# Router scores from per-chunk sums, other orders around chunk 1, and keys in two halves in an AdaLN block with linear attention and a routed expert

## The chip, the cores and the metric

The kernel runs on one NeuronCore of a Trainium2 chip. The metric is the device time of one execution in microseconds (us), the median of several runs. The core has five engines, each with its own instruction queue: TensorE (PE, matmuls into PSUM), VectorE (DVE), ScalarE (ACT), GpSimd (POOL) and SyncE (SP, DMA issues). The engines meet at semaphores that the program waits on and counts up by hand.

## What is computed

Two batches of 2048 tokens of width 256. Each goes through an adaptive layer norm, linear attention with 16 heads and rotary embedding, a residual, a second adaptive layer norm, and a feed-forward expert that is chosen per batch from the mean of the normalised tokens. Cut to what matters:

```python
mod = (silu(c) @ wmod).reshape(B, 6, 1, -1)
sa, ca, ga, sb, cb, gb = ...                       # ga, gb kept away from zero
h = layernorm(x) * (1 + ca) + sa
q, k, v = split_heads(h @ W_qkv)
q, k = rope(q), rope(k)
q_feat, k_feat = elu(q * SCALE) + 1, elu(k) + 1
kv, k_sum = einsum('bhtd,bhtv->bhdv', k_feat, v), k_feat.sum(axis=2)
attn = einsum(q_feat, kv) / max(einsum(q_feat, k_sum), 1e-6)
x = x + ga * (attn @ W_out)
h = layernorm(x) * (1 + cb) + sb
scores = h.mean(axis=1) @ Wr + br                  # (B, 8)
e = argmax(scores)                                 # one expert per batch
x = x + gb * (relu(h @ W1[e] + b1[e]) @ W2[e] + b2[e])
```

## The kernel before

A batch has NC = 4 chunks of 512 tokens, a chunk TPC = 4 tiles of 128 tokens. All of x stays in SBUF (xres). The order on every engine is written out by hand, one Python block for each engine; what an engine does next is fixed, and each step waits at the head of its queue for its semaphores. There is no planner.

The attention loop runs over batches b and chunks c. PE does k_product (keys of the chunk into psK, 128 tokens by 256 in each of 4 tiles), turn(0, b, c+1) (transposes of the normalised next chunk, xhat, into psT or psG), q_product (queries, transposed, into psQ) and kth(b, c-1), the key sums of the chunk before, 16 matmuls into psG. In batch 1 it also does turn(1, 0, c), the transposes of batch 0's second norm, and route_scores(0).

A chunk's keys go this way: DVE multiplies psK by the cosines into tk and by the sines into uk (k_products, L820 and L821, counted in s_km); POOL adds and subtracts the rope halves (k_rope, L440 and L441, s_ko); ACT takes the exponential into uk and the positive part into tk (k_exp, L616 and L617, s_ke); DVE joins them into kf (k_feature, L828, s_kf); PE sums them (kth, L1213, s_G). Queries go the same way (L798/L799, L424/L425, L610/L611, L804), one step later, with tq and uq. Before, chunks 0 to 2 go whole, 1024 columns at a time on DVE and ACT, and chunk 3 in two halves (K_PARTS).

A norm goes through DVE's statistics (L776, L780), POOL's constants of four columns (norm, L396 to L412: add, power, multiply, subtract), ACT's normalise_first (first norm, L568) or normalise (second, L557), PE's turn (L1121), and ACT's modulate (L580, into hfull and hhi; L584, into h2T for the second norm, which writes the sum over the chunk's tokens into hsum[:, k, c] as it goes). POOL's h_low (L419) makes the low part of h for the split products; chunks 0, 1 and 3 of batch 0 (WHOLE) go without.

The router: DVE's route_mean adds the four chunk sums (L835) and scales them by 1/T (L837), PE multiplies by Wr (route_scores, L1154), DVE's route_index adds the bias and finds the largest (L843 to L849), and SP loads that expert's weights. For batch 0 this lies in the middle of batch 1's loop: the mean behind DVE's query products of chunk 2, the scores between PE's key and query product of chunk 3, the index ahead of DVE's key products of chunk 3. For batch 1 it lies in the expert stage, in which PE alternates the hidden layer (L1089 into psT) and the projection over 64 steps.

DVE's gates (L862, two steps of 64x512) turn the gate rows into factors, one batch after chunk 0 and one after chunk 1's query products.

Of the kernel before, what the change touches and what calls it, by code (L numbers as in the profile page):

```python
# [58 lines left out]
K_PARTS = [[slice(0, TPC)]] * (NC - 1) + [[slice(0, TPC // 2), slice(TPC // 2, TPC)]]  # L59
KP = sum(map(len, K_PARTS))  # L60
# [5 lines left out]
def build(nc, x, wqk, wv, wout, wr, br, w1, b1t, w2, b2, c_t, wmod, eye, ropeq, ropek, mask_kv, mask_h, out):  # L66
    with ExitStack() as ctx:
# [20 lines left out]
        hsr = sb("hsr", [P, KD])  # L88
        hmean = sb("hmean", [P, KD])
# [113 lines left out]
        s_hm = sem("hmean_ready")  # L203
# [178 lines left out]
        def _(pool):  # L382
# [54 lines left out]
            def k_rope(b, c):  # L437
                for i, r in enumerate(K_PARTS[c]):
                    pool.wait_ge(s_km, b * KP + c + i + 1)
# [37 lines left out]
            for b in range(B):  # L477

                for c in range(NC):
# [4 lines left out]
                    else:  # L484
                        if b >= 1 and c == 1:
                            norm(1, b - 1, 3)
                        if c + 1 < NC:
                            h_low(b, c + 1)
                        if (b, c) == (0, 1):
                            norm(0, b, 3)  # L490
                        k_rope(b, c)
# [54 lines left out]
        def _(act_e):  # L546
# [14 lines left out]
            def normalise_first(b, c):  # L561

                act_e.wait_ge(s_nmr, 2 * ON_ACT.index((b, c)) + 2)
                if b >= 1:
                    act_e.wait_ge(s_G, (b - 1) * KP + c + len(K_PARTS[c]))
# [6 lines left out]
            def modulate(n, b, c):  # L572
# [9 lines left out]
                else:  # L582
                    for k in range(KD):
# [29 lines left out]
            def k_exp(b, c):  # L613
                for i, r in enumerate(K_PARTS[c]):
                    act_e.wait_ge(s_ko, b * KP + c + i + 1)
# [49 lines left out]
            for b in range(B):  # L665

                for c in range(NC):
# [6 lines left out]
                    if b >= 1 and c == 2:  # L674
                        normalise(b - 1, 3)
                    if c >= 1:
                        q_exp(b, c - 1)
                    if b >= 1 and c == 1:
                        modulate(1, b - 1, 2)
                    if (b, c) == (0, 1):  # L680
                        normalise_first(b, 3)
# [4 lines left out]
                    k_exp(b, c)  # L686
                if b == B - 1:
# [67 lines left out]
        def _(dve):  # L755
# [50 lines left out]
            def k_products(b, c):  # L806
# [4 lines left out]
                if c >= 1:  # L811
                    dve.wait_ge(s_kf, b * KP + c)
                ps = psK[:].rearrange("p a (m n) -> p (a m) n", n=D)
                for r in K_PARTS[c]:
# [8 lines left out]
            def k_feature(b, c):  # L823
                if c >= 2:
                    dve.wait_ge(s_G, b * KP + c - 1)
                for i, r in enumerate(K_PARTS[c]):
                    dve.wait_ge(s_ke, 2 * (b * KP + c + i + 1))
# [644 lines left out]
```

## Time and profile before

| what | value |
|---|---|
| median of 3 runs | 347.72 us (347.64 to 348.44) |
| the profiled execution, its own time | 348.37 us |
| its span in the profile | 346.6 us |
| PE busy | 335.9 us, 97% of the span |
| DVE, ACT, POOL busy | 252.4, 157.4, 172.1 us |
| mean granted clock of PE | 0.994 |

Times in the profile run from the start of the span. The attention of batch 0 takes it to about 62 us (loop) and 90 us (outputs), batch 1's loop from about 83 to 135, its outputs to about 167; the rest is the expert stage. A line of the order of time gives start and duration; merged lines give how many instructions they hold. An instruction's duration reaches a little into the next one's, so that steps are best taken start to start.

### The profile page before, as it was taken

How to read it: one execution, taken by the hardware profiler on the slowest of the kernel's cores; microseconds unless marked ns; L12 is line 12 of the kernel's file. 1: busy time of each engine (PE TensorE's matmuls, PEld its weight loads, DVE VectorE, ACT ScalarE, POOL GpSimd, SP SyncE). 2: the span in 40 equal slices, each digit the busy share in tenths (PEclk: the TensorE clock that was granted, in tenths of full speed). 3: DMA queues.
4: the chain of work that ended last, by engine and by line, in shares of the span. 5: the costliest groups of instructions: out<-in, count | busy, mean ns of one | idle time of the engine just before them, and what ended most of it. 6: DMA issues, size and time to landing. Idle time of an engine off the chain costs nothing.

```text
span 346.6 us, 5211 instructions
## 1 busy us (share of the span) xinstructions
PE 335.9 (97%) x1938; PEld 282.1 (81%) x1938; DVE 252.4 (73%) x422; ACT 157.4 (45%) x274; POOL 172.1 (50%) x181
## 2 busy tenths in 40 slices
PE   8999899999999979999999999999999999999996
PEld 4767677789788958788999898888888888888895
DVE  4599897698686776778896744738998587494752
ACT  1565845465898855235496422233443222222220
POOL 2449686289885973478994103007993220020200
PEclk9999999999999989999999999999999999999999
DMA  7992000000000024000000063100101001010011
GB/s 264 381 358 72 0 2 0 1 3 2 1 0 2 0 90 169 0 3 0 2 0 3 0 203 117 62 0 0 61 2 61 3 0 61 2 61 0 2 61 61
DMA packets 14890, 18.27 MB, mean 53 GB/s; under 512 B 1554, under 2 KB 12946, under 8 KB 14866
## 3 DMA queue, kind: packets, MB, share of 16 engines
q1 hardware_dynamic: 14066, 16.90, 14.6%
q10 hardware_dynamic: 800, 1.05, 0.9%
q8 instruction: 15, 0.25, 0.3%
q14 instruction: 9, 0.07, 0.1%
HBM read 13.76 MB, written 4.19 MB: 52 GB/s over the span
## 4 chain that ended last, share of the span: by engine, by line
PE 74%; POOL 8%; ACT 6%; DVE 5%; DMA 3%; issue 2%; SPq 1%; ACTq 0%; DVEq 0%; POOLq 0%
PE psT L1089 26%; PE psK L1089 7%; PE psG L1213 6%; PE psQ L1089 5%; PE psG L1305 4%; PE psK L1305 3%; PE psQ L1305 3%; DMA xres<-x 3%; PE psG L1307 2%; POOL qs L434 2%; PE psG L1265 2%; PE psQ L1265 2%; PE psK L1307 2%; PE psQ L1307 2%; PE psK L1243 2%
## 5 line engine op out<-in xcount | busy, mean ns | idle before, releaser
L659 ACT ACTIVATE act<-psT,b1c 128x512 f32<-128x512 f32 x64 | 43.8, 687 | 99.5 <-PE psT L1089 85.5
L467 POOL TENSOR_TENSOR xres<-xres,gb_b 128x1024 f32<-128x1024 f32 x8 | 20.3, 2534 | 100.4 <-PE psK L1307 39.5
L920 DVE CAST a_late<-act 128x512 fp32r<-128x512 f32 x32 | 25.4, 793 | 23.7 <-ACT act L659 23.7
L1089 PE MATMUL psT<-h2hi_even,w1split 128*128 128x512 f32 x128 | 35.9, 401 | 0.0
L1089 PE MATMUL psT<-h2hi_odd,w1split 128*128 128x512 f32 x128 | 35.2, 396 | 0.0
L1213 PE MATMUL psG<-xhat,kf 128*128 128x259 f32 x128 | 29.2, 382 | 1.3 <-DVE kf L828 0.9
L920 DVE CAST a<-act 128x512 fp32r<-128x512 f32 x32 | 17.6, 550 | 17.5 <-ACT act L659 17.3
L1213 PEld LDWEIGHTS psG<-xhat,kf 128*128 128x128 f32 x128 | 24.0, 189 | 6.7 <-issue 1.7
L922 DVE TENSOR_TENSOR a_late<-act,a_late 128x512 fp32r<-128x512 f32 x32 | 25.9, 810 | 1.1
L922 DVE TENSOR_TENSOR a<-act,a 128x512 fp32r<-128x512 f32 x32 | 24.8, 775 | 1.1
L1089 PEld LDWEIGHTS psT<-h2hi_even,w1split 128*128 128x128 f32 x128 | 22.0, 188 | 4.3 <-issue 0.4
L776 DVE BATCH_NORM_STATS2 stats<-xres 128x6 f32<-128x256 f32 x64 | 22.4, 411 | 3.8 <-DMA xres<-x 3.8
L1089 PEld LDWEIGHTS psT<-h2hi_odd,w1split 128*128 128x128 f32 x128 | 21.8, 188 | 3.8
L424 POOL TENSOR_TENSOR tq<-tq,uq 128x512 f32<-128x512 f32 x8 | 12.5, 1567 | 18.1 <-DVE uq L799 18.1
L446 POOL TENSOR_TENSOR w1split<-rawcat,w1split 128x256 fp32r<-128x256 f32 x16 | 16.4, 1035 | 7.2 <-ACT w1split L643 7.2
L1089 PE MATMUL psT<-h2lo_even,w1split 128*128 128x512 f32 x64 | 19.9, 391 | 0.0
L1089 PE MATMUL psT<-h2lo_odd,w1split 128*128 128x512 f32 x64 | 19.8, 391 | 0.0
L568 ACT ACTIVATE xhat<-xres,nmr,rstd 128x256 f32<-128x256 f32 x28 | 14.5, 592 | 6.2 <-POOL nmr L404 6.2
L828 DVE SCALAR_TENSOR_TENSOR kf<-uk,tk 128x1024 f32<-128x1024 f32 (+1 forms) x10 | 11.7, 1170 | 7.7 <-ACT tk L617 7.7
L434 POOL TENSOR_TENSOR qs<-qf,tk 128x1024 f32<-128x1024 f32 x5 | 12.2, 2432 | 9.5 <-ACT tk L626 9.5
L804 DVE SCALAR_TENSOR_TENSOR qf<-uq,tq 128x1024 f32<-128x1024 f32 x8 | 12.7, 1588 | 5.1 <-ACT tq L611 5.1
L456 POOL TENSOR_TENSOR w2split<-rawcat,w2split 128x256 fp32r<-128x256 f32 x16 | 15.3, 965 | 0.0
(194 smaller groups left out, 852.0 us busy)
## 6 DMA issues: line engine op xcount, KB each, us to landing
rawcat<-w SPq DMA_DIRECT2D x4, 1024.0 KB, 7.3
xres<-x SPq DMA_DIRECT2D x7, 512.0 KB, 9.2
out<-xres SPq DMA_DIRECT2D x7, 512.0 KB, 2.9
rq<-ropeq SPq DMA_DIRECT2D x4, 512.0 KB, 9.9
rawcat<-wmod SPq DMA_DIRECT2D x1, 768.0 KB, 8.1
xres<-x ACTq DMA_DIRECT2D x1, 512.0 KB, 3.8
rawcat<-wmod SPq DMA_DIRECT2D x1, 512.0 KB, 5.4
h2T<-wqk ACTq DMA_DIRECT2D x1, 512.0 KB, 6.5
```

The source lines that it names most:

```text
L434: pool.tensor_tensor(qs[c % 2][:], qf[:, :, toks(c)], rwide[c % 2].unsqueeze(1).to_broadcast([P, 2, CH]), ALU.mult).then_inc(s_qs, 1)
L446: pool.tensor_tensor(w1split[:, f, 1, :, :], w1raw[:, :, at], w1split[:, f, 0, :, :].bitcast(F32), ALU.subtract).then_inc(s_w1, 1)
L456: pool.tensor_tensor(w2lo[:, f, :], w2raw[:, f, :], w2hi[:, f, :].bitcast(F32), ALU.subtract).then_inc(s_w2, 1)
L467: pool.tensor_tensor(v, v, gb_b2[:].unsqueeze(1).to_broadcast([P, TPC, D]), ALU.add).then_inc(s_xb, 1)
L659: act_e.activation(act[t % 2][:], psT[:, t % 2, :], ACT.Relu, bias=b1c[:, b, f:f + 1]).then_inc(s_act, 1)
L776: last = dve.bn_stats(stats[:, i, r, :], xres[:, b, TPC * c + r, :])
L920: dve.tensor_copy(ahi[t % RING], act[t % 2][:]).then_inc(s_ahi, 1)
L922: dve.tensor_tensor(alo[t % RING], act[t % 2][:], ahi[t % RING].bitcast(F32), ALU.subtract).then_inc(s_a, 1)
L1089: mm = pe.matmul(ps, lhs[k][a], rhs[k][r], start=first and j == 0, stop=last and j == len(passes) - 1, skip_group_check=shared)
L1213: mm = pe.matmul(psG[:, f, 0:D + 3], kf[c % 2][:, r, f * P:(f + 1) * P], xhat[c][:, r, :], start=(c == 0 and r == 0), stop=(c == NC - 1 an ...
L1305: pe.matmul(ps, ahi[t % RING][:, at], w2split[:, f, :, :].rearrange("p a n -> p (a n)"), start=(f == 0), stop=False, skip_group_check=True)
L1307: mm = pe.matmul(ps[:, 0:D], alo[t % RING][:, at], w2hi[:, f, :], start=False, stop=(f == NF - 1), skip_group_check=True)
```

## The change

Three things. The router: PE multiplies each of the four chunk sums by Wr itself and adds them up in PSUM (8 products for 2); DVE's sum and scaling go, the factor 1/T joins the bias step, and DVE takes the index right behind the query products of chunk 2, ahead of the key feature of chunk 2. ACT's first modulation of batch 1's second norm waits for batch 0's scores, since it writes hsum again. The orders around chunk 1: in batch 0, POOL does the key rope of chunk 1 ahead of the norm constants of chunk 3; ACT does the key exponential of chunk 1, then the normalisation of chunk 3, then the query exponential of chunk 1; PE does the transposes of chunk 3 behind the query product of chunk 2 instead of ahead of it. In batch 1, ACT does the normalisation of batch 0's chunk 3 (second norm) one chunk earlier, behind the query exponential of chunk 0. And K_PARTS: every chunk's keys go in two halves of two tiles each; the counts of all waits follow (KN = 2 for each chunk, KP = 8 for each batch).

```diff
-K_PARTS = [[slice(0, TPC)]] * (NC - 1) + [[slice(0, TPC // 2), slice(TPC // 2, TPC)]]
-KP = sum(map(len, K_PARTS))
+K_PARTS = [slice(0, TPC // 2), slice(TPC // 2, TPC)]
+KN = len(K_PARTS)
+KP = NC * KN
...
@@ POOL
+                        k_rope(b, c)
                         if (b, c) == (0, 1):
                             norm(0, b, 3)
-                        k_rope(b, c)
...
@@ ACT
             def modulate(n, b, c):
...
                 else:
+                    if b >= 1 and c == 0:
+                        act_e.wait_ge(s_rt, b)
...
                     if b >= 1 and c == 1:
                         normalise(b - 1, 2)
-                    if b >= 1 and c == 2:
-                        normalise(b - 1, 3)
-                    if c >= 1:
+                    if c >= 1 and (b, c) != (0, 2):
                         q_exp(b, c - 1)
                     if b >= 1 and c == 1:
+                        normalise(b - 1, 3)
                         modulate(1, b - 1, 2)
-                    if (b, c) == (0, 1):
-                        normalise_first(b, 3)
                     if b >= 1 and c == 2:
                         modulate(1, b - 1, 3)
...
                     k_exp(b, c)
+                    if (b, c) == (0, 1):
+                        normalise_first(b, 3)
+                        q_exp(b, c)
...
@@ DVE
             def k_feature(b, c):
                 if c >= 2:
-                    dve.wait_ge(s_G, b * KP + c - 1)
-                for i, r in enumerate(K_PARTS[c]):
-                    dve.wait_ge(s_ke, 2 * (b * KP + c + i + 1))
+                    dve.wait_ge(s_G, b * KP + (c - 1) * KN)
+                for i, r in enumerate(K_PARTS):
+                    dve.wait_ge(s_ke, 2 * (b * KP + c * KN + i + 1))
...
-            def route_mean(b):
-
-                dve.wait_ge(s_hT[1], b * NC + NC)
-                dve.tensor_reduce(hsr[:], hsum[:], AX.X, ALU.add).then_inc(s_hsr, 1)
-                dve.wait_ge(s_hsr, 3 * b + 1)
-                dve.tensor_scalar(hmean[:], hsr[:], 1.0 / T, None, ALU.mult).then_inc(s_hm, 1)
-
             def route_index(b):
...
-                dve.tensor_tensor(score[:], route_ps(b)[0:1, 0, 0:E], br_sb[:], ALU.add).then_inc(s_hsr, 1)
+                dve.scalar_tensor_tensor(score[:], route_ps(b)[0:1, 0, 0:E], 1.0 / T, br_sb[:], ALU.mult,
+                                         ALU.add).then_inc(s_hsr, 1)
...
-                    if c == NC - 1 and b >= 1:
-                        route_index(b - 1)
...
                     if c == 2 and b >= 1:
-                        route_mean(b - 1)
+                        route_index(b - 1)
...
@@ PE
             def route_scores(b):
-                pe.wait_ge(s_hm, b + 1)
+                pe.wait_ge(s_hT[1], b * NC + NC)
...
                 for k in range(KD):
-                    mm = pe.matmul(route_ps(b)[0:1, 0, 0:E], hmean[:, k:k + 1], wr_sb[:, k, :],
-                                   start=(k == 0), stop=(k == KD - 1))
+                    for c in range(NC):
+                        mm = pe.matmul(route_ps(b)[0:1, 0, 0:E], hsum[:, k, c:c + 1], wr_sb[:, k, :],
+                                       start=(k == 0 and c == 0), stop=(k == KD - 1 and c == NC - 1))
...
                         k_product(b, c)
-                        if c + 1 < NC:
+                        if c + 1 < NC and (b, c) != (0, 2):
                             turn(0, b, c + 1)
...
                     q_product(b, c)
+                    if (b, c) == (0, 2):
+                        turn(0, b, c + 1)
```

The same loop over two halves replaces the old one in k_rope, k_exp, k_products and kth.

## Rows read from the trace of the kernel before

**Rows 1.** Page, busy time by engine, and PE's granted clock in 40 slices.

```profile
PE 335.9 (97%) x1938; PEld 282.1 (81%) x1938; DVE 252.4 (73%) x422; ACT 157.4 (45%) x274; POOL 172.1 (50%) x181
...
PEclk9999999999999989999999999999999999999999
```

**Rows 2.** Who made PE wait: total us, times, longest.

```profile
PE psT L1154 <- DVE hmean L837: 2.1, 1, 2.1
```

**Rows 3.** Stretches by engine: length, busy times, granted clock, DMA share, GB/s.

```profile
121.60:123.80 2.20, 0.06 (x2) 0.01 (x2) 2.17 (x4) 1.47 (x2) 1.36 (x2) 1.00 0.00 0
123.80:126.70 2.90, 2.90 (x11) 2.28 (x12) 2.83 (x8) 0.67 (x1) 2.25 (x2) 0.50 0.00 0
```

**Rows 4.** PE in order of time, batch 1: start, duration, idle before in brackets.

```profile
102.87 3.74 PE L1213 MATMUL psG<-xhat,kf 128*128 128x259 f32 x16 [0.32 <-ACT hhi L580]
...
111.32 0.73 PE L1089 MATMUL psQ<-hhi,wqk_hi 128*128 128x512 f32 x2
...
114.23 3.67 PE L1213 MATMUL psG<-xhat,kf 128*128 128x259 f32 x16
...
123.79 0.25 PE L1154 MATMUL psT<-wr_sb,hmean 128*1 128x8 f32 x4 [2.14 <-DVE hmean L837]
123.97 1.22 PE L1089 MATMUL psQ<-hhi,wqk_hi 128*128 128x512 f32 x2
...
128.33 7.17 PE L1213 MATMUL psG<-xhat,kf 128*128 128x259 f32 x32
135.14 1.28 PE L1089 MATMUL psT<-h2hi_even,w1split 128*128 128x512 f32 x4
...
195.95 0.24 PE L1154 MATMUL psG<-wr_sb,hmean 128*1 128x8 f32 x4
```

**Rows 5.** ACT, DVE and POOL in order of time, ahead of the router's scores.

```profile
107.58 0.78 ACT L584 ACTIVATE h2T<-psT,modcol 128x512 f32<-128x512 f32 x1 [1.12 <-PE psT L1121]
...
118.87 0.78 ACT L584 ACTIVATE h2T<-psT,modcol 128x512 f32<-128x512 f32 x1 [0.90 <-PE psT L1121]
...
118.00 1.87 DVE L804 SCALAR_TENSOR_TENSOR qf<-uq,tq 128x1024 f32<-128x1024 f32 x1 [1.64 <-ACT tq L611]
...
122.47 1.27 DVE L837 TENSOR_SCALAR hmean<-hsr 128x2 f32<-128x2 f32 x1
123.65 1.21 DVE L828 SCALAR_TENSOR_TENSOR kf<-uk,tk 128x1024 f32<-128x1024 f32 x1
...
122.44 1.27 POOL L424 TENSOR_TENSOR tq<-tq,uq 128x512 f32<-128x512 f32 x1 [1.41 <-DVE uq L799]
```

**Rows 6.** DVE, POOL, ACT and PE in order of time, batch 0 around chunk 1.

```profile
31.30 1.34 DVE L804 SCALAR_TENSOR_TENSOR qf<-uq,tq 128x1024 f32<-128x1024 f32 x1 [0.47 <-ACT tq L611]
...
31.52 1.19 POOL L396 TENSOR_TENSOR vare<-mv,consts 128x4 f32<-128x4 f32 x1
...
34.40 2.08 ACT L568 ACTIVATE xhat<-xres,nmr,rstd 128x256 f32<-128x256 f32 x4 [3.13 <-POOL nmr L404]
...
36.53 1.09 PE L1121 MATMUL psT<-ident,xhat 128*128 128x128 f32 x8 [0.67 <-ACT xhat L568]
...
41.38 3.77 PE L1213 MATMUL psG<-xhat,kf 128*128 128x259 f32 x16 [0.95 <-DVE kf L828]
```

**Rows 7.** DVE, POOL and ACT in order of time, halves of batch 1's chunk 3.

```profile
125.31 0.66 DVE L820 TENSOR_TENSOR tk<-psK,rk 128x512 f32<-128x512 f32 x1
125.90 0.67 DVE L821 TENSOR_TENSOR uk<-psK,rk 128x512 f32<-128x512 f32 x1
...
126.65 0.74 POOL L440 TENSOR_TENSOR tk<-tk,uk 128x256 f32<-128x256 f32 x1 [0.65 <-DVE uk L821]
127.34 0.74 POOL L441 TENSOR_TENSOR tk<-tk,uk 128x256 f32<-128x256 f32 x1
...
129.55 0.61 ACT L616 ACTIVATE uk<-tk 128x512 f32<-128x512 f32 x1
130.07 0.61 ACT L617 ACTIVATE tk<-tk 128x512 f32<-128x512 f32 x1
```

More of the change, by code:

```diff
@@ L87, in build @@
         hsum = sb("hsum", [P, KD, NC])
-        hsr = sb("hsr", [P, KD])
-        hmean = sb("hmean", [P, KD])
         score = sb("score", [1, E])
@@ L202, in build @@
         s_hsr = sem("route_chain")
-        s_hm = sem("hmean_ready")
         s_rt = sem("route_scores_in_psum")
@@ L437, in k_rope @@
             def k_rope(b, c):
-                for i, r in enumerate(K_PARTS[c]):
-                    pool.wait_ge(s_km, b * KP + c + i + 1)
+                for i, r in enumerate(K_PARTS):
+                    pool.wait_ge(s_km, b * KP + c * KN + i + 1)
                     pool.tensor_tensor(tk[:, r, 0, :], tk[:, r, 0, :], uk[:, r, 1, :], ALU.subtract)
@@ L564, in normalise_first @@
                 if b >= 1:
-                    act_e.wait_ge(s_G, (b - 1) * KP + c + len(K_PARTS[c]))
+                    act_e.wait_ge(s_G, (b - 1) * KP + (c + 1) * KN)
                 act_e.wait_ge(s_xh[0], b * NC + c)
@@ L613, in k_exp @@
             def k_exp(b, c):
-                for i, r in enumerate(K_PARTS[c]):
-                    act_e.wait_ge(s_ko, b * KP + c + i + 1)
+                for i, r in enumerate(K_PARTS):
+                    act_e.wait_ge(s_ko, b * KP + c * KN + i + 1)
                     act_e.activation(uk[:, r, :, :], tk[:, r, :, :], ACT.Exp).then_inc(s_ke, 1)
@@ L811, in k_products @@
                 if c >= 1:
-                    dve.wait_ge(s_kf, b * KP + c)
+                    dve.wait_ge(s_kf, b * KP + c * KN)
                 ps = psK[:].rearrange("p a (m n) -> p (a m) n", n=D)
-                for r in K_PARTS[c]:
+                for r in K_PARTS:
                     n = (r.stop - r.start) * 2
@@ L824, in k_feature @@
                 if c >= 2:
-                    dve.wait_ge(s_G, b * KP + c - 1)
-                for i, r in enumerate(K_PARTS[c]):
-                    dve.wait_ge(s_ke, 2 * (b * KP + c + i + 1))
+                    dve.wait_ge(s_G, b * KP + (c - 1) * KN)
+                for i, r in enumerate(K_PARTS):
+                    dve.wait_ge(s_ke, 2 * (b * KP + c * KN + i + 1))
                     dve.scalar_tensor_tensor(kf[c % 2][:, r, :], uk[:, r, :, :].rearrange("p t a n -> p t (a n)"), 1.0,
@@ L842, in route_index @@
                 dve.wait_ge(s_const[CWR], 32)
-                dve.tensor_tensor(score[:], route_ps(b)[0:1, 0, 0:E], br_sb[:], ALU.add).then_inc(s_hsr, 1)
-                dve.wait_ge(s_hsr, 3 * b + 2)
+                dve.scalar_tensor_tensor(score[:], route_ps(b)[0:1, 0, 0:E], 1.0 / T, br_sb[:], ALU.mult,
+                                         ALU.add).then_inc(s_hsr, 1)
+                dve.wait_ge(s_hsr, 2 * b + 1)
                 dve.max(top8[:], score[:]).then_inc(s_hsr, 1)
-                dve.wait_ge(s_hsr, 3 * b + 3)
+                dve.wait_ge(s_hsr, 2 * b + 2)
                 if b >= 1:
@@ L1065, in _ @@
                     gated_b2(0)
-                if t == TURN2[NC - 1] + 1:
-                    route_mean(B - 1)
                 if t == TURN2[NC - 1] + 3:
@@ L1163, in k_product @@
                     if c >= 1:
-                        pe.wait_ge(s_km, b * KP + c)
+                        pe.wait_ge(s_km, b * KP + c * KN)
                     for r in range(TPC):
@@ L1174, in k_product @@
                 if c >= 1:
-                    pe.wait_ge(s_km, b * KP + c)
+                    pe.wait_ge(s_km, b * KP + c * KN)
                 elif b >= 1:
@@ L1207, in kth @@
             def kth(b, c):
-                for i, part in enumerate(K_PARTS[c]):
-                    pe.wait_ge(s_kf, b * KP + c + i + 1)
+                for i, part in enumerate(K_PARTS):
+                    pe.wait_ge(s_kf, b * KP + c * KN + i + 1)
                     for r in range(part.start, part.stop):
```

## The prediction, made before the result was known

> **What bounds the kernel now.** I read the shares of the page first: TensorE (PE) is busy for 97% of the span and its clock row is full almost throughout [rows 1]. So only PE's own gaps, and stretches at the lower clock, can be won; 422 DVE and 181 POOL instructions have slack on average, and their average says nothing. Then I read who made PE wait. The longest wait that the change touches is the router's in batch 0: its score matmuls (L1154) waited 2.1 us for the mean from DVE [rows 2]. The stretches show what followed: for 2.2 us PE is as good as idle, and for the next 2.9 us the granted clock is 0.50, that is 1.2 instead of 2.4 GHz [rows 3]. In order of time: the query product of chunk 2 begins at 111.32 and the key sums behind it at 114.23, so a query product takes 2.9 at full clock; the one behind the router begins at 123.97 and its key sums at 128.33, so it takes 4.36 [rows 4]. The gap (2.14) and the slow clock (about 1.5) together are some 3.6 us. Why was the mean late? Not the data: ScalarE's last modulation with its sums starts at 118.87 and takes 1.6. DVE was late: it did the query feature at 118.00 (after waiting for ScalarE), two rope products, the sum, and then a 128x2 scaling that took 1.27 where nothing else ran on it; POOL's 512-wide rope step began at 122.44 and took the same 1.27 [rows 5]. The two shut each other out.
>
> The same page shows the other two gaps at stake, in batch 0: 0.67 ahead of the transposes of chunk 3 (36.53) and 0.95 ahead of the key sums of chunk 1 (41.38) [rows 6]. The others that the change touches are smaller, as the 0.32 ahead of the key sums at 102.87 [rows 4].
>
> **The router.** Removed: the wait on DVE's mean, the sum and the scaling (2 DVE instructions per batch). Added: PE does 16 instead of 4 instructions per batch. Four took from 123.79 to 123.97, so 0.045 each [rows 4]; 12 more are 0.54. For batch 0 this lies in the stretch summed below; for batch 1 it sits at 195.95 in the expert stage, in a stream of PE that shows no wait before it [rows 4], so **+0.54** in full (bounds 0.4 and 0.8: the same matmuls closer packed, or each delayed by its own weight load). The new wait of ScalarE's modulation in batch 1 for the scores of batch 0 costs nothing: those are there some 50 us before. Moving the argmax ahead of chunk 2's key feature makes DVE wait for PE instead: behind it on DVE are the key feature of chunk 2 and the rope products of chunk 3, and PE's key sums wait for both.
>
> **Batch 1, walked with the new order.** Halved key steps cost about: DVE 0.60 per half product (125.31 to 125.90), POOL 0.69, ScalarE 0.52, each start to start [rows 7]; four halves are 2.4, 2.8 and 2.1, some 0.15 to 0.3 more than two whole ones (a whole POOL step took 1.27 [rows 5], a whole DVE feature 1.21). On ScalarE this delays the modulation that PE awaits at 102.87 (now with 0.32 of wait [rows 4]) by 0.14; the cover elsewhere is PE's own work. ScalarE's normalisation for chunk 3 (2.0) moves from ahead of the query exponent of chunk 1 to ahead of the modulation at 107.58, where ScalarE stood idle for 1.12 [rows 5]: there it delays the next steps by about 0.9, which the transposes at PE (done with at 110.35) still cover by 0.4, and it is gone from the path to the router. So PE ends the key product of chunk 3 at about 121.6 as before; ScalarE's last modulation has then been done for over 1 us (it starts right after the transposes, as at 118.87) and the scores run at once: 121.6 + 16 x 0.045 = 122.3. The query product needs DVE's products of chunk 2. In the trace the feature ahead of them began at 118.00, when ScalarE's query exponent let it; with the 2.0 of normalisation gone and 0.9 added ahead, ScalarE lets it go at about 116.9, DVE runs it from 117.2, behind POOL's subtraction, to 118.4, and the products to 120.7: in time. It runs at full clock: 122.3 + 2.9 = 125.2. Key sums of chunk 2: DVE has waited in the argmax until 122.3; with 0.5 for it (124.86, the end of the whole feature in [rows 5], to 125.31 in [rows 7]) it is free at 122.85, then shut out by POOL (its key rope from 118.4 takes 2.76, two query rope steps 2.5) to 123.6, and two half features end at 124.8: in time. 6.8 for both chunks' sums (128.33 to 135.14) makes 3.4 each, so PE is through chunk 2's at 128.6. Chunk 3's first half: DVE products 124.8 + 1.2 = 126.0, POOL 1.4, ScalarE 1.05, DVE 0.6 with some 0.15 of hand-overs: 129.2. PE waits about 0.6; the second half (some 130.5) is needed at 130.9. End: 129.2 + 3.4 = 132.6 to 132.8, where the trace has 135.14. **Gain 2.4**; without the last wait 3.1, and with the first half 0.8 later 1.5. What follows moves with it: the expert's load starts from the argmax, which ends 2.5 earlier (122.85 for 125.3). Late next is the feature of chunk 3.
>
> **Batch 0, walked with the new order.** Here the change swaps two PE waits. The transposes of chunk 3 stand behind the query product of chunk 2 now, and POOL does the key rope of chunk 1 ahead of the normalisation constants of chunk 3. In the trace POOL's 2.37 step ends at 31.52, and DVE's query feature, issued at 31.30, takes 1.34 for a step that is 1.13 elsewhere; POOL's 4-column addition, issued at 31.52, takes 1.19 [rows 6]. One ends where the other may start. The Trainium skill says the same as a rule (SBUF — State Buffer, Who interferes with whom): a DVE instruction with two SBUF inputs and a GpSimd instruction that reads SBUF exclude each other for the whole instruction, and whichever issued first goes first. It speaks against halves: each of the added boundaries is a place to be overtaken. By it POOL's query rope step, issued before DVE's second half feature of chunk 0, gets between the halves, DVE is later at the gates, and the sum is the one taken below, +0.2; if DVE kept the port, its gates and features would come ahead of the constants, the upper bound below, +1.0. The trace agrees with the rule where it shows both issues (31.30 and 31.52).
>
> From the rows: POOL is free at 31.5, shut out by the query feature until 32.65; four half rope steps 2.76, 35.4; the constants took 1.76 (32.64, the end of 31.30 + 1.34, to ScalarE's start at 34.40), 37.2; two DVE gate steps of 0.6 (half-width, as the products) get between, 38.3; ScalarE's normalisation 2.0, **40.4**. PE meanwhile has done chunk 2's key product and, since it needs DVE's query products of chunk 1 (35.0, or 35.7 where DVE's half feature has waited for a POOL step), its query product by 38.1 to 38.6. So PE now waits some 1.8 (to 2.3) at the transposes (behind which stand chunk 1's key sums and the second modulation columns), ends them 0.9 later at 41.3 and starts the key sums where it did at 41.38. Behind them, the shift matmul needs the modulation of chunk 3, which ScalarE now does after the query exponent of chunk 1: 0.2 late. Sum for batch 0: **+0.2**. Bounds: no DVE step gets between, -0.9; both half features of chunk 1 and the gates get between, xhat at 41.5 and +1.0. I take the middle, since in the trace the gates and the feature of chunk 1 stood in each other's way with POOL just as often. The other halves of batch 0 are hidden: chunk 0's feature has 2 us until its sums, chunk 2's 4.
>
> **Sum.** -2.4 + 0.54 + 0.2 = -1.65. Profiled execution: span 346.6, time 348.37, 0.65 above the median of 347.72. 348.37 - 1.65 = 346.7 on its own scale, 346.1 on that of the medians.
>
> **Rivals.** (1) *The clock falls in batch 0.* PE's new gap there is 1.8, and is all in one place; the old gaps, 0.67 and 0.95, were apart and the clock stayed at 1.00, while after 2.14 it was 0.50 [rows 3]. If it falls, chunk 1's sums and what follows lose what the router's gap lost, 1.5: -0.1, that is 347.6. For it: 1.8 is nearer to 2.14. Against it: matmuls stand thick before and after.
> (2) *Slower: chunk 3's normalisation comes too late.* Place: POOL's queue between the key rope and the constants. Each DVE step that gets in costs 0.6, a whole feature 1.13. If the transposes start at 42.1, the sums of chunk 1 start at 43.0 (+1.6), the gap is 3.5 and the clock falls (+1.5): -2.4 + 0.54 + 1.6 + 1.5 = +1.3, 349.0. It decides from a start of the transposes after 41.9 on.
> (3) *Better.* DVE's gates end before POOL reaches the constants; xhat(0,3) at 39.4, -0.9 for +0.2, and PE is not kept waiting by chunk 3's feature (-0.6): -3.4, or 344.4.
> (4) *The halves do nothing*: the port serialises them, so that both of chunk 2's features end as a whole one would. That is in the walk already; the time would be the forecast's.
>
> **How the numbers follow.** Forecast with (4) 0.47, rival (1) 0.24, (2) 0.15, (3) 0.14. What a measurement of this kernel can tell from no change is about 0.3%, 1.04 us. The forecast's own bounds (1.5 to 3.1 for batch 1, -0.9 to +1.0 for batch 0) put a fifth of it within that; rival (1) is within it but for small tails. So faster 0.53, same 0.31, slower 0.16. Range: below 344.6 half of (3), above 348.6 most of (2): 344.6 to 348.6.
>
> **What would show it.** Right: no wait of the scores' matmuls, clock 1.00 behind them, 16 instructions in about 0.7, the argmax near 122.8; PE's longest new wait at the transposes of batch 0's chunk 3, at 1.8, with the key sums of chunk 1 starting within 1 us of 41.4; the key sums of batch 1 ending at about 132.7. Wrong: a granted clock of 0.50 behind the transposes (rival 1), their start after 41.9 (rival 2), a wait of over 1 us ahead of chunk 3's key sums in batch 1, or DVE standing in the argmax for much longer than 1.5 us.

## The result and the profile after

The changed kernel takes 346.35 us in the median of 5 runs against 348.24 for the kernel before, beside it; the ratio is 0.9953 with a 95% interval of 0.9939 to 0.9966, which is 1.64 us less. The forecast was 1.65 less. The medians lie 1.89 apart, and the span of the profiled execution is 344.5 us, 2.1 below the 346.6 of before. So the sum came out, but partly by luck: batch 0 came 0.9 better than forecast, batch 1 0.65 worse and the second router 0.25 better. The experiments below are mostly about these terms.

In most executions of the kernel before (33 of the 49 beside the experiments), the clock falls behind the router's gap as in the profile shown (spans of 346.5 to 347.0); in the others it does not (345.7 to 346.8).

The page after, answering to [rows 1]: the one slice of lower clock is gone.

```profile
PE 334.5 (97%) x1962; PEld 281.0 (82%) x1962; DVE 254.7 (74%) x436; ACT 158.2 (46%) x286; POOL 174.3 (51%) x193
...
PEclk9999999999999999999999999999999999999999
```

Who made PE wait in the changed kernel (total, times, longest; the answer to [rows 2]): the router's mean no longer stands there, and chunk 3's key feature does.

```profile
PE psT L1111 <- ACT xhat L566: 1.9, 2, 1.2
...
PE psG L1204 <- DVE kf L828: 1.7, 1, 1.7
PE psQ L1079 <- DVE xres L885: 0.4, 1, 0.4
```

PE of the changed kernel in order of time (start, duration, idle before), answering to [rows 4] and [rows 6]; lines 1111, 1125, 1145 and 1204 are the transposes, the shift matmul, the router's scores and the key sums.

```profile
24.79 1.04 PE L1111 MATMUL psT<-ident,xhat 128*128 128x128 f32 x8
...
39.86 1.09 PE L1111 MATMUL psT<-ident,xhat 128*128 128x128 f32 x8 [1.25 <-ACT xhat L566]
40.79 3.67 PE L1204 MATMUL psG<-xhat,kf 128*128 128x259 f32 x16
44.48 1.03 PE L1125 MATMUL psT<-wv_sb,modcol 128*2 128x256 f32 x4
...
89.95 1.04 PE L1111 MATMUL psT<-ident,h2T 128*128 128x128 f32 x8
...
120.61 0.55 PE L1145 MATMUL psT<-wr_sb,hsum 128*1 128x8 f32 x16
121.09 0.74 PE L1079 MATMUL psQ<-hhi,wqk_hi 128*128 128x512 f32 x2
...
124.00 3.66 PE L1204 MATMUL psG<-xhat,kf 128*128 128x259 f32 x16
129.36 3.77 PE L1204 MATMUL psG<-xhat,kf 128*128 128x259 f32 x16 [1.70 <-DVE kf L828]
132.78 1.28 PE L1079 MATMUL psT<-h2hi_even,w1split 128*128 128x512 f32 x4
...
193.63 0.55 PE L1145 MATMUL psG<-wr_sb,hsum 128*1 128x8 f32 x16
194.10 1.20 PE L1079 MATMUL psT<-h2hi_odd,w1split 128*128 128x512 f32 x4
```

The scores run at once and take 0.48 for 16 instructions (120.61 to 121.09), and the query product behind them 2.91 (121.09 to 124.00) for the 4.36 of before. The new wait of 1.70 stands two steps later.

Four more rows of the kernel before; the first three cut its span at the same events, and the last stands behind the second router's scores (195.95 in [rows 4]):

```profile
24.69 1.04 PE L1121 MATMUL psT<-ident,xhat 128*128 128x128 f32 x8
...
45.09 1.03 PE L1135 MATMUL psT<-wv_sb,modcol 128*2 128x256 f32 x4
...
90.56 1.04 PE L1121 MATMUL psT<-ident,h2T 128*128 128x128 f32 x8
...
196.13 1.19 PE L1089 MATMUL psT<-h2hi_odd,w1split 128*128 128x512 f32 x4
```

With the first hidden product (135.14 in [rows 4], 132.78 after) every run falls into four stretches. A: from batch 0's transposes of chunk 2 to the shift matmul (the orders around chunk 1). B: to the first transposes of the second norm (chunk 3 of batch 0, outputs). C: to the first hidden product (batch 1's loop with the router). D: to the end of the span (with the second router). All in us, from the starts of these instructions in each run's one profile; before, e6, e7 and e10 were caught in an execution with a fall of the clock:

| kernel | A | B | C | D | span |
|---|---|---|---|---|---|
| before | 20.40 | 45.47 | 44.58 | 211.5 | 346.6 |
| changed | 19.69 | 45.47 | 42.83 | 211.7 | 344.5 |
| e1 router only | 20.45 | 45.47 | 43.74 | 211.7 | 346.3 |
| e2 whole keys | 20.04 | 45.47 | 42.84 | 211.8 | 345.2 |
| e3 old orders, batch 0 | 19.06 | 45.91 | 42.85 | 211.7 | 344.6 |
| e4 index late | 19.69 | 45.47 | 42.64 | 211.7 | 344.4 |
| e5 query steps of chunk 2 later | 19.68 | 45.47 | 41.46 | 211.7 | 343.1 |
| e6 norm of chunk 3 late | 19.70 | 45.48 | 44.99 | 211.7 | 346.5 |
| e7 halves only | 19.03 | 45.89 | 44.22 | 211.4 | 345.2 |
| e8 = e3 and e5 | 19.08 | 45.92 | 41.44 | 211.7 | 343.4 |
| e9 = e8, features first | 18.05 | 47.02 | 41.41 | 211.7 | 342.9 |
| e10 chunk 3's constants slower | 22.47 | 45.47 | 42.84 | 211.7 | 347.4 |

So the change took 0.71 in A, 1.75 in C, and gave 0.2 to 0.3 back in D. (What lies before A varies by up to 0.6 from profile to profile, with the arrival of the first loads.)

### The profile page after: what moved, and what is told of

The parts are those of the page before. It is cut to its first block, busy times and chain, and to the rows that moved or that the text cites. A ratio compares the mean times of both kernels' runs of the same rounds, so it can differ in the third digit from the quotient of the medians.

```text
span 344.5 us, 5297 instructions
## 1 busy us (share of the span) xinstructions
PE 334.5 (97%) x1962; PEld 281.0 (82%) x1962; DVE 254.7 (74%) x436; ACT 158.2 (46%) x286; POOL 174.3 (51%) x193
## 4 chain that ended last, share of the span: by engine, by line
PE 74%; POOL 9%; ACT 6%; DVE 5%; DMA 3%; issue 1%; SPq 1%; DVEq 0%; ACTq 0%; POOLq 0%
PE psT L1079 26%; PE psK L1079 7%; PE psG L1204 6%; PE psG L1296 4%; PE psQ L1079 4%; PE psK L1296 3%; PE psQ L1296 3%; DMA xres<-x 3%; PE psG L1298 2%; POOL qs L432 2%; PE psG L1256 2%; PE psQ L1256 2%; PE psK L1298 2%; PE psQ L1298 2%; PE psK L1234 2%
## 5 line engine op out<-in xcount | busy, mean ns | idle before, releaser
L828 DVE SCALAR_TENSOR_TENSOR kf<-uk,tk 128x512 f32<-128x512 f32 x16 | 17.0, 1095 | 4.4 <-ACT tk L617 4.3
L422 POOL TENSOR_TENSOR tq<-tq,uq 128x512 f32<-128x512 f32 x8 | 11.1, 1382 | 16.7 <-DVE uq L799 16.7
L439 POOL TENSOR_TENSOR tk<-tk,uk 128x256 f32<-128x256 f32 x16 | 16.6, 1036 | 0.0
```

Source lines behind the costliest of these rows:

```text
L439: pool.tensor_tensor(tk[:, r, 1, :], tk[:, r, 1, :], uk[:, r, 0, :], ALU.add).then_inc(s_ko, 1)
L828: dve.scalar_tensor_tensor(kf[c % 2][:, r, :], uk[:, r, :, :].rearrange("p t a n -> p t (a n)"), 1.0, tk[:, r, :, :].rearrange("p t a n -> ...
```

## The experiments

**e1, the router alone.**

The router's part of the change on the kernel before; shown are PE's wait and DVE's order.

```diff
-                pe.wait_ge(s_hm, b + 1)
+                pe.wait_ge(s_hT[1], b * NC + NC)
...
-                        route_mean(b - 1)
+                        route_index(b - 1)
```

> The kernel before with the router's part of the change alone (scores from the per-chunk sums, the index ahead of chunk 2's key feature); the keys of chunks 0 to 2 whole and all other orders as before. Theory: the router's gap and the slow clock behind it go, but what is late next is the feature of chunk 3 in batch 1. DVE's query products of chunk 2 still end at 122.3, the argmax follows at 122.9, the feature of chunk 2 gets the port behind POOL at 123.7 and ends at 124.8, and chunk 3's products and feature come only 0.5 us earlier than before; the first half is ready at about 130.7, where PE would want it at 128.6. So a new wait of some 2 us ahead of chunk 3's key sums, which end at about 134.2 (135.14 before), and 0.3 to 0.5 more at the second router: 0.4 to 0.7 us faster than before, 347.6. Rival: the router alone carries the gain, the other parts are ornament: the span is 344.5 to 345 as with the whole change.

Measured: 348.01 against 348.37, ratio 0.9993 (0.9984 to 1.0002), 0.25 us and not told from nothing. C is 0.84 shorter and D 0.25 longer. The gap of 2.14 and the slow clock are gone (granted clock 1.00 from 120 to 135), and PE now waits elsewhere:

```profile
121.88 0.55 PE L1144 MATMUL psT<-wr_sb,hsum 128*1 128x8 f32 x16
122.74 0.74 PE L1078 MATMUL psQ<-hhi,wqk_hi 128*128 128x512 f32 x2 [0.31 <-DVE uq L798]
...
131.15 3.77 PE L1203 MATMUL psG<-xhat,kf 128*128 128x259 f32 x16 [1.84 <-DVE kf L827]
```

The 3.6 us that the router seemed to cost were not there to be had: the slow clock had lain over a wait for chunk 3's feature that comes to light without it. The kernel before shows how near that wait was:

```profile
130.79 0.69 DVE L828 SCALAR_TENSOR_TENSOR kf<-uk,tk 128x512 f32<-128x512 f32 x1 [3.02 <-ACT tk L617]
```

This is chunk 3's first half feature, done at about 131.5. PE, slowed, came to it at about 131.7 (128.33 and half of the 6.8 to 135.14), so only some 0.3 us were left. The theory's form holds and the rival falls. The size depends on what is compared: in the profiled stretches it is 0.84 less 0.25, that is 0.6, within the 0.4 to 0.7 expected; the ratio's 0.25 also counts the executions of the kernel before in which the clock did not fall.

**e2, the keys of chunks 0 to 2 whole again.**

```diff
-K_PARTS = [slice(0, TPC // 2), slice(TPC // 2, TPC)]
+K_PARTS = [[slice(0, TPC)]] * (NC - 1) + [[slice(0, TPC // 2), slice(TPC // 2, TPC)]]
```

> The changed kernel with the keys of chunks 0 to 2 whole again (chunk 3 in halves as before); router and new orders kept. Theory: the halves are worth little by themselves. In batch 0 the rope, the constants and the normalisation of chunk 3 end at most 0.3 later, in batch 1 the feature of chunk 2 ends with the port at about 124.5 either way. Span 344.5 to 345.0 and ratio to the kernel before 0.995 to 0.997. Rival: the halves carry the gain of batch 0 and half of batch 1's: span 345.8 or more.

Measured: ratio 0.9954 (0.9940 to 0.9967). The profiled span is 345.2, above the expected range; the other four executions have 344.7 to 344.8. C is 42.84, that of the changed kernel: beside the new order the halves gain nothing in batch 1. In A they are worth 0.35. With the new orders the halves bring hardly anything, as the theory had it; but see e3, e6 and e7.

**e3, batch 0's old orders around chunk 1.**

```diff
@@ POOL
-                        k_rope(b, c)
                         if (b, c) == (0, 1):
                             norm(0, b, 3)
+                        k_rope(b, c)
...
@@ ACT
-                    if c >= 1 and (b, c) != (0, 2):
+                    if c >= 1:
                         q_exp(b, c - 1)
+                    if (b, c) == (0, 1):
+                        normalise_first(b, 3)
...
                     k_exp(b, c)
-                    if (b, c) == (0, 1):
-                        normalise_first(b, 3)
-                        q_exp(b, c)
@@ PE
-                        if c + 1 < NC and (b, c) != (0, 2):
+                        if c + 1 < NC:
                             turn(0, b, c + 1)
...
-                    if (b, c) == (0, 2):
-                        turn(0, b, c + 1)
```

> The changed kernel with the orders of batch 0 around chunk 1 as before (constants of chunk 3 ahead of chunk 1's key rope on POOL, normalisation of chunk 3 ahead of the key exponent on ScalarE, transposes of chunk 3 ahead of chunk 2's query product on PE); router, halves and batch 1's order kept. Theory: the changed kernel's shift matmul begins at 44.48 instead of 45.09, and that 0.6 is owed to these orders: with the old ones PE waits again at the transposes (about 0.6) and at chunk 1's key sums (about 0.9), and the span is 345.1. Rival: it is owed to the halves, which let chunk 1's feature end earlier in either order: span 344.5 or less.

Measured: ratio 0.9941 (0.9927 to 0.9954), no worse than the whole change. A is 19.06, 0.63 shorter than with the new orders; B is 0.44 longer. My theory falls: the 0.6 of batch 0 is not owed to the orders. With halves, the new orders cost 0.6 in A, and 0.2 when B is counted in.

**e4, the argmax behind chunk 2's feature.**

```diff
-                    if c == 2 and b >= 1:
-                        route_index(b - 1)
...
+                    if c == NC - 1 and b >= 1:
+                        route_index(b - 1)
```

> The changed kernel with the argmax put back behind chunk 2's key feature, just ahead of chunk 3's key products on DVE. It asks what makes PE wait 1.70 us ahead of chunk 3's key sums. Theory: DVE loses little in the argmax (0.39 of waiting, 0.55 of work) and 1.5 to POOL's port, since the two half features take 2.69 for 1.2; without the argmax ahead the features begin 0.9 earlier, the products of chunk 3 0.6 earlier, but ScalarE's query exponent and h2 step stand ahead of the key exponent, so that chunk 3's feature gains 0.2 at most; and the expert's weights come 2 us later, so that the first hidden product, at 132.78 in the changed kernel, would wait for them. Span 344.4 to 344.9. Rival: DVE's standing in the argmax is what costs, and the wait of 1.70 falls to below 0.8: span 343.6.

Measured: ratio 0.9940 (0.9926 to 0.9954); C is 0.19 shorter, the wait 1.46 instead of 1.70. DVE standing in the argmax makes 0.24 of that wait and not the rest. The later expert weights, which I feared, did not make PE wait: the first hidden product follows the key sums as in the changed kernel (3.41 behind their start, for 3.42).

**e5, chunk 2's query steps behind chunk 3's keys.**

```diff
@@ POOL, behind chunk 3's key rope and two w1_low
-                    if (b, c) != (B - 1, NC - 1):
+                        q_rope(b, c - 1)
+                    if (b, c) not in ((B - 1, NC - 2), (B - 1, NC - 1)):
                         q_rope(b, c)
...
@@ ACT
-                    if c >= 1 and (b, c) != (0, 2):
+                    if c >= 1 and (b, c) not in ((0, 2), (B - 1, NC - 1)):
                         q_exp(b, c - 1)
...
@@ ACT, behind the copy of the turned key sums
+                else:
+                    q_exp(b, NC - 2)
...
@@ DVE
-                    if c >= 1:
+                    if c >= 1 and (b, c) != (B - 1, NC - 1):
                         q_feature(b, c - 1)
...
@@ DVE, behind den_scale(b, 1)
+                    q_feature(b, NC - 2)
```

> The changed kernel with one thing moved in batch 1: the query rope of chunk 2 (POOL), its exponent (ScalarE) and its feature (DVE) go behind the keys of chunk 3, POOL's behind the first two low weight parts, ScalarE's behind the copy of the turned key sums, DVE's behind the second reciprocal. It asks whether the wait of 1.70 us ahead of chunk 3's key sums is made by chunk 2's query steps, which hold POOL's port against chunk 2's key feature (two halves take 2.69 us for 1.2) and stand ahead of the key exponent on ScalarE. Theory: yes; the feature of chunk 2 ends at about 122.95 instead of 124.42, the rope products of chunk 3 at 125.5 instead of 126.95, chunk 3's first half is ready at 127.5 and PE waits less than 0.3; the key sums end near 131.1 instead of 132.78 and the span is 342.8 to 343.3, if the postponed steps find room in the stretch that follows. Rival: the wait goes elsewhere, to the first hidden product (weights, low parts) or to the denominators, which wait for the postponed feature: span 344.3 or more.

Measured: 345.03, ratio 0.9903 (0.9888 to 0.9917), span 343.1; C is 1.37 shorter than in the changed kernel. DVE and POOL in order of time, first the changed kernel:

```profile
121.73 2.69 DVE L828 SCALAR_TENSOR_TENSOR kf<-uk,tk 128x512 f32<-128x512 f32 x2
124.55 0.69 DVE L820 TENSOR_TENSOR tk<-psK,rk 128x512 f32<-128x512 f32 x1
...
128.62 0.69 DVE L828 SCALAR_TENSOR_TENSOR kf<-uk,tk 128x512 f32<-128x512 f32 x1 [1.58 <-ACT tk L617]
...
120.89 1.28 POOL L422 TENSOR_TENSOR tq<-tq,uq 128x512 f32<-128x512 f32 x1 [0.57 <-DVE uq L799]
122.13 1.73 POOL L423 TENSOR_TENSOR tq<-tq,uq 128x512 f32<-128x512 f32 x1
```

and then e5, with PE's wait:

```profile
121.78 1.26 DVE L831 SCALAR_TENSOR_TENSOR kf<-uk,tk 128x512 f32<-128x512 f32 x2
123.17 0.69 DVE L823 TENSOR_TENSOR tk<-psK,rk 128x512 f32<-128x512 f32 x1
...
127.24 0.69 DVE L831 SCALAR_TENSOR_TENSOR kf<-uk,tk 128x512 f32<-128x512 f32 x1 [1.58 <-ACT tk L618]
...
127.99 3.77 PE L1208 MATMUL psG<-xhat,kf 128*128 128x259 f32 x16 [0.27 <-DVE kf L831]
```

The same two half features, begun at the same time, take 1.26 instead of 2.69 once POOL's query rope is out of the way. Everything behind them is 1.38 earlier, and PE's wait falls from 1.70 to 0.27. The edit also moves ScalarE's exponential and DVE's query feature, but the whole gain arises at this pair: 1.43 there, and 1.38 at each step behind it. So chunk 2's query rope on POOL made the wait; that is shown.

The Trainium skill's rule (SBUF — State Buffer, Who interferes with whom) is that a DVE instruction with two SBUF inputs and a GpSimd instruction that reads SBUF exclude each other for the whole instruction. The trace agrees: in the changed kernel the two halves take 0.99 and 1.77, and they end some 0.55 behind the ends of POOL's two steps (122.17 and 123.86).

**e6, batch 0's last normalisation back in its old place.**

```diff
+                    if b >= 1 and c == 2:
+                        normalise(b - 1, 3)
                     if c >= 1 and (b, c) != (0, 2):
                         q_exp(b, c - 1)
                     if b >= 1 and c == 1:
-                        normalise(b - 1, 3)
                         modulate(1, b - 1, 2)
```

> The changed kernel with batch 0's last normalisation of the second norm put back where it was on ScalarE (one chunk later, ahead of chunk 1's query exponent). The router alone gained 0.84 us between the transposes at 90 and the first hidden product, the whole change 1.75, the change without halves 1.74. Theory: the missing 0.9 is this one order. With the old place the query exponent of chunk 1 ends about 2 later, DVE's query products of chunk 2 at about 121.7 instead of 120.7, PE's query product waits some 0.3 to 0.5 for them, the argmax and the feature come later with them; that stretch takes 43.7 instead of 42.8, and the span is 345.4. Rival: the halves do in batch 1 what the order does (either is enough): span 344.5 to 344.8.

Measured: ratio 0.9982 (0.9965 to 0.9999) over 12 runs of two kinds: six with spans of 344.9 to 345.1, and six with 346.5 to 347.4 in which the mean clock is 0.993 or 0.994. The profile is one of these; the stretches are those of PE's wait and of the key sums behind it (length, busy times of PE, PEld, DVE, ACT and POOL, granted clock, DMA share, GB/s):

```profile
127.80:129.75 1.95, 0.01 (x1) 0.00 (x1) 0.69 (x1) 1.73 (x4) 1.29 (x2) 1.00 1.08 366
129.75:133.00 3.25, 3.25 (x10) 2.64 (x11) 2.70 (x3) 1.13 (x3) 2.35 (x2) 0.70 0.21 65
```

Of the order itself, 0.5 us is shown (spans of 345.0 for 344.5 without the fall, and in the profile chunk 3's key sums begin 39.89 into C, for 39.41): the 0.9 that I ascribed to it was too much. The halves do the other 0.4 where the old order stands, so that the rival was half right. But the old order lengthens the wait from 1.70 to 1.94, and there the clock falls in half of the executions. In the changed kernel it stays:

```profile
127.60:129.40 1.80, 0.10 (x2) 0.04 (x1) 0.69 (x1) 1.58 (x4) 1.10 (x2) 1.00 1.09 369
129.40:132.70 3.30, 3.30 (x15) 2.88 (x16) 2.78 (x3) 1.10 (x3) 2.43 (x2) 1.00 0.35 110
```

**e7, the halves alone on the kernel before.**

```diff
-K_PARTS = [[slice(0, TPC)]] * (NC - 1) + [[slice(0, TPC // 2), slice(TPC // 2, TPC)]]
+K_PARTS = [slice(0, TPC // 2), slice(TPC // 2, TPC)]
```

> The kernel before with the keys in halves alone; router and orders as before. With the old orders of batch 0 and the rest of the change, the stretch from chunk 2's transposes to the shift matmul took 19.06 us, with the change as it is 19.69, before 20.40. Theory: the halves are what gains in batch 0 (1.3), and the new orders there take 0.6 of it away; some 0.4 is given back at chunk 3's key sums. In batch 1 the router's wait stays (2.1 us, with the fall of the clock behind it). Span 345.5 to 345.9. Rival: the halves need the other parts, and the span stays at 346.4 or more.

Measured: 347.03, ratio 0.9958 (0.9944 to 0.9971), span 345.2, a little below the theory's 345.5. By the ratio this one part does nearly what the whole change does; in the profiled spans it is 1.4 of the 2.1. The router's gap is still there (1.99), and the mean clock is at 0.994 or 0.995 in 4 of the 5 executions. POOL, DVE, ACT and PE in order of time show how, against [rows 6]:

```profile
31.07 0.20 POOL L397 TENSOR_TENSOR vare<-mv,consts 128x4 f32<-128x4 f32 x1
...
32.44 0.49 POOL L403 TENSOR_TENSOR mrs<-mv,rstd 128x4 f32<-128x4 f32 x1
...
31.66 1.22 DVE L805 SCALAR_TENSOR_TENSOR qf<-uq,tq 128x1024 f32<-128x1024 f32 x1
...
33.25 2.08 ACT L569 ACTIVATE xhat<-xres,nmr,rstd 128x256 f32<-128x256 f32 x4 [2.44 <-POOL nmr L405]
...
35.39 1.09 PE L1122 MATMUL psT<-ident,xhat 128*128 128x128 f32 x8
40.01 3.77 PE L1214 MATMUL psG<-xhat,kf 128*128 128x259 f32 x16 [0.71 <-DVE kf L829]
```

In the kernel before, DVE's query feature was issued at 31.30, ahead of POOL's constants for chunk 3, and the first of these took 1.19. With halves DVE comes to it at 31.66, the constants are ahead, and the same step takes 0.20; the normalisation starts 1.15 earlier and PE does not wait for it. Of the 1.15, POOL's earlier arrival is 0.45 (31.07 for 31.52), and the order of issue between the two engines is 0.7: 0.99 less at the first constant, 0.29 more at the third (0.49 for 0.20).

**e8, e3 and e5 together** (batch 0's old orders, batch 1's late query steps).

Shown are ScalarE's lines, in which the two edits meet; the others are those of e3 and e5.

```diff
-                    if c >= 1 and (b, c) != (0, 2):
+                    if c >= 1 and (b, c) != (B - 1, NC - 1):
                         q_exp(b, c - 1)
+                    if (b, c) == (0, 1):
+                        normalise_first(b, 3)
```

> Both at once: the changed kernel with batch 0's old orders around chunk 1, and with chunk 2's query steps of batch 1 behind chunk 3's keys. Theory: the two lie in different batches and add up; from batch 0's old orders 0 to 0.2 (1.3 gained up to the shift matmul, 0.4 given back at chunk 3's key sums), from the query steps 1.2 to 1.7: span 342.7 to 343.3. Rival: the wait returns at another place in either: span 344.3 or more.

Measured: 344.77, ratio 0.9895 (0.9881 to 0.9910). The profiled execution has a span of 343.4, with 1.3 us of waiting for a load at the start, and the other three have 342.8 to 342.9, as expected; the stretches are e3's A and B and e5's C, so the two add up, and the sum is 0.2 better than e5, within the intervals.

**e9, e8 with DVE's features ahead of the gates and of chunk 2's query feature in batch 0.**

```diff
@@ chunk 1: the second gates behind wout_g
-                    if c == 1 and b == 0:
-                        gates(1)
...
+                        if b == 0:
+                            gates(1)
...
@@ chunk 3
-                    if c >= 1 and (b, c) != (B - 1, NC - 1):
-                        q_feature(b, c - 1)
                     if (b, c) == (0, NC - 1):
                         k_feature(b, c)
+                    if c >= 1 and (b, c) != (B - 1, NC - 1):
+                        q_feature(b, c - 1)
```

> The kernel with batch 0's old orders and chunk 2's late query steps in batch 1, and two more steps of DVE moved in batch 0: the second gates behind chunk 1's key feature instead of ahead of it, and chunk 2's query feature behind chunk 3's key feature instead of ahead of it. In the kernel it starts from, the gates took 2.85 us for 1.2 and chunk 1's feature 2.27 for 1.2, in turn with POOL's rope steps, and PE waited 0.72; the query feature of chunk 2 held POOL's rope of chunk 3's second half for 1.2, and PE waited 0.18. Theory: with the features first neither wait is left, 0.7 to 0.9 less, span 341.9 to 342.3 (from 342.9 in its executions without a fall of the clock). Rival: it is POOL's query rope and not the gates that keeps the feature from the port, and what stands late next takes most of it: span 342.6 or more.

Measured: 344.84, ratio 0.9898 (0.9883 to 0.9912): nothing beyond e8. Against e8, A is 1.03 shorter, as hoped, and B 1.10 longer. PE in order of time:

```profile
39.16 3.67 PE L1207 MATMUL psG<-xhat,kf 128*128 128x259 f32 x16
...
56.60 3.77 PE L1207 MATMUL psG<-xhat,kf 128*128 128x259 f32 x16 [0.45 <-DVE kf L830]
...
61.86 0.66 PE L1364 MATMUL psK<-ident,tk 128*128 128x128 f32 x4 [0.62 <-DVE tk L1004]
```

The wait at chunk 1 is gone (39.16 has none) and stands at chunk 3's feature and at DVE's copy of the key sums. A and B together are 65.87 before, 65.16 in the changed kernel, and 64.97, 64.92, 65.00 and 65.07 in e3, e7, e8 and e9: past 0.9 gained, batch 0 gives back behind chunk 1 what it is given there. What sets that floor I have not isolated; that DVE and POOL steps wait for each other is likely, but not shown.

**e10, one more POOL step ahead of batch 0's offsets of chunk 3.**

```diff
+                        if (b, c) == (0, 3):
+                            pool.tensor_tensor(spare[:], vare[:, i, :], consts[:, 1, :], ALU.pow)
                         pool.tensor_tensor(mrs[:, i, :], mv[:, i, :, 0], rstd[:, i, :], ALU.mult).then_inc(s_nmr, 1)
```

> The changed kernel with one more step of 1.0 us on POOL (a power of four columns into a spare tile, used by nobody) ahead of the offsets of batch 0's chunk 3. It lengthens PE's wait at chunk 3's transposes from 1.25 us to about 2.2, where the granted clock stayed at 1.00 behind 1.25, and was 0.50 behind the router's 2.14 in the kernel before. First theory: behind a gap this long the clock falls here too, in some or all executions; a fall costs 1.5, so that the span goes from 344.5 by 1.0 to 345.5 without a fall and to 347.0 with one. Rival: as the query product ahead of the gap and the key sums behind it keep PE thick, the clock stays, and only the 1.0 is lost: 345.5 in every execution. Either way, a loss below 0.6 would show that something behind the transposes has slack that I don't know of.

Measured: median 349.05, ratio 1.0002 (0.9988 to 1.0017) over 12 runs, again of two kinds: five with spans of 345.5 to 345.9 and seven with 347.2 to 347.4. The profile is of the second kind; first the added step and PE, then the stretches:

```profile
36.45 1.43 POOL L402 TENSOR_TENSOR spare<-vare,consts 128x4 f32<-128x4 f32 x1
...
41.17 1.64 PE L1114 MATMUL psT<-ident,xhat 128*128 128x128 f32 x8 [2.45 <-ACT xhat L569]
42.61 4.83 PE L1207 MATMUL psG<-xhat,kf 128*128 128x259 f32 x16
```

```profile
38.00:41.00 3.00, 0.72 (x4) 0.23 (x2) 3.00 (x6) 1.97 (x4) 2.92 (x4) 1.00 0.01 3
41.00:44.00 3.00, 2.83 (x12) 2.55 (x13) 0.81 (x2) 2.63 (x4) 3.00 (x5) 0.59 0.00 0
44.00:47.00 3.00, 3.00 (x13) 2.54 (x12) 2.87 (x3) 2.90 (x6) 0.19 (x1) 0.84 0.00 0
```

The step takes 1.43 and not 1.0, and PE's wait grows by 1.20, from 1.25 to 2.45. The clock falls in 7 of 12 executions, and the fall costs 1.6 more. One small step on POOL thus takes back the whole gain of the change. The first theory holds.

## Why the prediction was right in its sum and wrong in its terms

| term | predicted | measured |
|---|---|---|
| batch 0 (A and B) | +0.2 | -0.71 |
| batch 1 (C) | -2.4 | -1.75 |
| second router (D) | +0.54 | +0.29 |
| sum | -1.65 | -2.1 in the span, -1.64 by the ratio |

Batch 0 and batch 1 lie within the bounds that the prediction gave them, the second router just below its own. Of its signs of being wrong one came: a wait of over 1 us ahead of chunk 3's key sums.

**The router.** The step was right: the scores follow the key product at once, the clock stays at 1.00, the query product takes 2.91. Its price was too high: 16 instructions take 0.48 and not 0.72. The prediction charged each added one with a quarter of what four take (0.045), but the 12 added ones took 0.30, which is 0.025 each. So the second router costs 0.29 (0.47 from 193.63 to 194.10, for the 0.18 of before), just below the lower bound of 0.4.

**Batch 1.** Right: the feature of chunk 3 is late next, DVE hardly stands in the argmax (0.39), the normalisation on ScalarE is hidden in its new place (PE shows no wait between 102.26 and 129.36). The term that failed is "PE waits about 0.6": it was 1.70, and so PE's longest new wait, which the prediction had put in batch 0. For a comparison with the walk, the 0.6 that the changed kernel is ahead at C's start has to be added to its times. PE then came to chunk 2's key sums at 124.6 for 125.2 (0.24 of that is the router's), so 0.6 earlier than in the walk, and chunk 3's feature came 0.75 later: the two half features ended at 125.0 for 124.8, the products began another 0.15 later, and from there to the key sums it took 4.8 for the 4.4 allowed. From start to start that makes the wait 1.95; 1.70 is what the profile counts, from the end of the last matmul. The end at 132.78 is the 132.7 of the prediction only by luck, since batch 0's gain is in it: with the 0.6 added it is 133.4, within the bounds (132.0 to 133.6), on their late side. I had named POOL's port as the cause of the late feature of chunk 2, but not asked what it would be worth to move POOL's step; e5 shows 1.4.

**Batch 0.** The swap, a new wait at the transposes and none at chunk 1's sums, came as foreseen. The wait is 1.25 for 1.8, and the key sums start at 40.79 for 41.3. The step that failed is the one that called the halves hidden and the swap of orders even. The four combinations give A as 20.40 with whole keys and the old orders, 20.04 with the new orders alone (e2), 19.03 to 19.06 with the halves alone (e7, e3) and 19.69 with both. So the halves gain 1.3 to 1.4 where the old orders stand (0.9 with what B gives back); the new orders gain 0.4 with whole keys, and cost 0.6 with halves. I looked only at how long the halved steps take, and not at what their shift of 0.4 does to the order of issue between DVE and POOL; yet the row from which I took the exclusion (31.30 against 31.52) was the one that turned over. In the walk itself, POOL was free at 31.18 and not 31.5, and the constants took 2.7 (34.97 to 37.7) and not 2.9; the 0.2 for a late shift matmul did not come either, as PE shows no wait ahead of it (44.48):

```profile
31.18 0.72 POOL L438 TENSOR_TENSOR tk<-tk,uk 128x256 f32<-128x256 f32 x1
31.87 1.72 POOL L439 TENSOR_TENSOR tk<-tk,uk 128x256 f32<-128x256 f32 x1
...
34.97 0.19 POOL L394 TENSOR_TENSOR vare<-mv,consts 128x4 f32<-128x4 f32 x1
...
36.34 0.62 POOL L400 TENSOR_TENSOR mrs<-mv,rstd 128x4 f32<-128x4 f32 x1
37.04 0.65 POOL L402 TENSOR_TENSOR nmr<-consts,mrs 128x4 f32<-128x4 f32 x1
```

DVE's steps got between POOL's at three places here (1.72, 0.62 and 0.65 for steps of 0.7 and 0.2): the query feature, one gate step and one half feature, where the walk had the query feature and two gate steps.

**The rivals.** The fall of the clock at the transposes did not come; the gap there was 1.25, not 1.8; e10 shows its price (1.6 for the 1.5 given) and that it comes in 7 of 12 executions when the gap is 2.45 in the profile. Rival 2, the late normalisation, needs the transposes after 41.9; they began at 39.86, and in e10 at 41.17 with the fall all of the gain was gone. Rival 3's wait-free chunk 3 is what e5 reached by another way. Rival 4 was right for batch 1 beside the new order (e2) and wrong for batch 0.

**The price of the clock.** I counted 3.6 for the router's gap with its slow clock, and then put the next wait in again by the walk; the walk was the sound part. Without it the router alone would have been put at -3.3, and e1 shows -0.6 in the stretches and -0.25 by the ratio.

## What to carry to other kernels

Where two engines shut each other out, splitting a step changes who is issued first: list each pair of steps that meet there and whose issue times lie within a step's length, since any shift can turn these over, for the better (e7: 0.7 us at the constants) or the worse. A stall is worth only the distance to the next wait on the same path, so walk on to it before counting (the router's 3.6 us were worth 0.84 in their stretch). And look for the step that shuts out the critical one and isn't needed soon: moving it (e5) gave 1.4 us, two thirds of the 2.1 of the whole change.

## What was not expected

The fall of the clock is not certain where it is possible. By the waits of each kernel's one profile, it came behind 1.94 us in 6 of 12 executions (e6), behind 1.99 in 4 of 5 (e7), behind the router's 2.14 in 33 of 49 and behind 2.45 in 7 of 12 (e10); behind 1.84 (e1) it came in none of 11, and behind 1.70 and 1.25 (the changed kernel) in none of 5. Where nothing else is late it costs 1.6 to 1.8 us each time (e10, e6), but only 0.5 to 0.7 in the kernel before, by the mean spans with and without it. There the next wait lies close behind, as e1 shows; an execution of the kernel before without the fall was not profiled.
